# Where the joined weights of the cross attention are made: between the passes of the slot attention, not at the end of its third pass

## The chip, the cores and the metric

The kernel runs on all 8 cores of one Trainium2 chip. Every core does the whole slot attention of the first layer in its first two passes and only its own 128 rows of x after that. The time is that of the slowest core in device microseconds; a kernel's time is the median of its runs. Engines are called by their names in the profile: PE (TensorE; PEld its weight loads), DVE (VectorE), ACT (ScalarE), POOL (GpSimd), SP (the queue that issues DMAs).

## The reference, cut to what matters

```python
# first layer: slot attention, three passes over 6404 context rows
for _ in range(3):
    sn = rmsnorm(slots); q = sn @ Wq.T
    attn = softmax(q k^T * SCALE, over the slots); attn /= sum over the context
    slots = gru_cell(attn @ v, slots)
x = x + tanh(g) * slots
x = x + tanh(g) * ffn0(layernorm(x))           # 64 small experts
# second layer: cross attention, 16 heads of 64
q = x @ Wq; k, v = split(layernorm(context) @ Wkv)
out = softmax(q k^T / 8) v, heads side by side
x = x + tanh(g) * (out @ Wo)
x = x + tanh(g) * ffn1(x)                      # 8 experts
```

The second layer's weights can be joined ahead of it, head by head: Wk and Wq to one 128x128 matrix `wqk_h`, Wv and Wo to one 128x128 matrix `wvo`, for 16 heads. They depend on no activation. A further term, `o_const`, is the bias of the layernorm pushed through the sum over the heads of Wv Wo.

## The kernel before, in words

A **pass** (`it` = 0, 1, 2) goes over UT = 51 tiles of 128 context rows. For each tile PE makes the scores (six 512-column fp16 matmuls, lines 789 to 791) into a pair of PSUM banks, DVE takes a maximum (1109) and its negative (1112), ACT the exponentials (974) with their sum, DVE the reciprocal (1120), ACT the high part of the scaled row (980), DVE its low part `slot_vl` (1133 in passes 1 and 2), POOL the low part of the exponentials (1080); then PE adds the tile's values to the sums (812, 819, 826). Passes 1 and 2 do this for 1024 slots, pass 3 (`own`) for the core's own 128. Scores run LEAD = 3 tiles ahead.

**Between the passes** stands the GRU: gates on PE (851), sigmoids and tanh on ACT (1024, 1029, 1010), sums on DVE (1215, 1221, 1203, 1209), which write the new slots in two halves; then for each half a projection (243) and a mean of squares (247) on PE, Ln and Exp on ACT (262, 264), a scale on DVE (270), the high part on ACT (276), the low part on DVE (281), and the first scores (777, 778, 781). PE's order is written out by hand. Where it would wait it runs fillers: matmuls of zeros, 512 columns, by `keep_awake` (61) or by `zero_sums` (842), which also opens the PSUM accumulators in banks 4 to 6.

**The turned context rows** (`turn_ln`, 835 and 836) need two small matmuls per tile; 43 of them run in pass 2, in every step from 5 on, and 8 in pass 3, in steps 3, 9, ... 45. ACT copies each three steps later (960). In steps UT-5 and UT-4 PE waits until all 51 are copied.

**The joins** (`Joins`): `total` is 8 fp32 matmuls of 128 rows (171); `const` is one (177); `product(n)`, n = 0 to 3, is 8 fp32 matmuls of 64 rows each (188) into two banks, which are copied into `wvo` (n = 0, 1) and `wqk_h` (n = 2, 3) by `act_copy` (202) or `dve_copy` (217). All of it stands at the end of pass 3: `total` in step UT-3, `product(0)` in UT-2, `const` in UT-1, products 1 and 2 between the last values and the transposes of the averages (925), product 3 after the last gates. An fp32 matmul leaves two records in the trace. Their weights are loaded at the start of the kernel into a part of `w0`; when all products are made, SP loads the second half of the first FFN's weights over them (754).

The block of the slot attention ends when every engine has reached its end; the first FFN starts with its own norm after it.

Of the kernel before, what the change touches and what calls it, by code (L numbers as in the profile page):

```python
# [22 lines left out]
UT = -(-M // P)  # L23
# [120 lines left out]
class Joins:  # L144
# [5 lines left out]
    ROUNDS = (("vo", 0), ("vo", 1), ("qk", 0), ("qk", 1))  # L150
    BANKS = ((1, 3), (5, 7), (1, 3), (5, 7))
    SUM_BANK, CONST_BANK = 5, 7

# [14 lines left out]
    def total(self, pe):  # L168
        pe.wait_ge(self.loaded, 16 * 4)
# [9 lines left out]
    def product(self, pe, n):  # L179
        which, r = self.ROUNDS[n]  # L180
        lhs, rhs = (self.wv_t, self.wo) if which == "vo" else (self.wq_t, self.wk_t)
        if n >= 2:
            pe.wait_ge(self.copied[n - 2], 2)
        for s in range(INNER // P // 2):
# [471 lines left out]
def slot_attention(k, scope, sq, a):  # L656
# [10 lines left out]
    def cut(j):  # L667
# [19 lines left out]
    acc = [ps[:, ACC + i // 3, (D + 1) * (i % 3):(D + 1) * (i % 3) + D + 1] for i in range(TT)]  # L687
    AWAKE_OWN = 6
    AWAKE, AWAKE_GATES = 9, 10

# [11 lines left out]
    LN_TURNS = ({s: n for n, s in enumerate(LN_STEPS[0])}, {s: LN_COUNT[0] + n for n, s in enumerate(LN_STEPS[1])},  # L702
                {3 + 6 * n: LN_COUNT[0] + LN_COUNT[1] + n for n in range(LN_COUNT[2])})

# [40 lines left out]
    with nc.Block() as block:  # L745
# [11 lines left out]
        def _(pe):  # L757
            opening.tensor(pe)
            for it in range(NITER):
                n0, own = it * UT, own_only(it)  # L760
                if it:
                    sq.products(pe, it, 0, 2)
                    for h in range(2):
                        sq.mean_squares(pe, it, h, h)
                    sq.products(pe, it, 1, 3)

                def scores(j):
# [61 lines left out]
                def turn_ln(n):  # L829
# [3 lines left out]
                    if n >= 1:  # L833
                        pe.wait_ge(nt_done, n)
                    pe.matmul(ps[:, ln_bank(it), 0:P], k.n_rows[:, n, 0, :], k.ident_h[:, :], start=True, stop=True)
                    pe.matmul(ps[:, ln_bank(it), P:2 * P], k.n_rows[:, n, 1, :], k.ident_h[:, :], start=True, stop=True).then_inc(nt_ps, 1)
# [3 lines left out]
                def zero_sums():  # L840
                    for n in [i % (1 if own else 3) for i in range(AWAKE if it else 3)]:
                        pe.matmul(ps[:, ACC + n, :], k.zero_h[:, 0:P], k.zero_h[:, :], start=True, stop=False, skip_group_check=True)

                if it:
                    zero_sums()

# [19 lines left out]
                if not it:  # L866
# [3 lines left out]
                    pe.wait_ge(opening.w_copied, 2)  # L870
                    zero_sums()
                if own:
                    for j in range(UT + 1):
                        if j + LEAD < UT:
                            scores(j + LEAD)
                        if j >= 1:
                            early_gates(j - 1)
                            if j == UT - 2:
                                pe.wait_ge(exp_done, n0 + UT - 1)
                                joins.product(pe, 0)  # L880
                            values(j - 1)
                        turn_ln(ln_turn(it, j))
                        if j == UT - 5 or j == UT - 4:

                            pe.wait_ge(nt_done, UT)
                            keep_awake(k, pe, ln_bank(it), 1)
                        elif j == UT - 3:
                            joins.total(pe)
                        elif j == UT - 2:
                            keep_awake(k, pe, GR, 2)  # L890
                        elif j == UT - 1:
                            pe.wait_ge(exp_done, n0 + UT)
                            joins.const(pe)
                            keep_awake(k, pe, GR, 2)
                    pe.wait_ge(joins.const_copied, 1)
                    joins.product(pe, 1)
                    joins.product(pe, 2)
                else:
# [31 lines left out]
                for h in range(len(halves(it))):  # L930
# [5 lines left out]
                    gate(GN, 2, h, False, True, True).then_inc(n_ps, 1)  # L936
                if own:
                    joins.product(pe, 3)

                pe.wait_ge(z_ready, gates_before(it) + 1)  # L940
                keep_awake(k, pe, GZ, AWAKE_OWN if own else AWAKE_GATES)
            pe.wait_ge(slots_ready, 2 * NITER + 1)
# [3 lines left out]
        def _(act):  # L946
            opening.scalar(act)
            for it in range(NITER):
                n0, own = it * UT, own_only(it)
                if it:  # L950
                    act.preload_act_table_set("natural_log_exp_and_others")
                    sq.square_last(act, it)
                    sq.roots(act, it, (0, 1))
                    sq.highs(act, it)

                def turned_ln(n):
# [25 lines left out]
                if own:  # L982
                    for j in range(UT + 1):
# [4 lines left out]
                        turned_ln(ln_turn(it, j - 3))  # L988
                    for odd in range(2):
                        joins.act_copy(act, 0, odd)  # L990
                else:
# [28 lines left out]
                if own:  # L1020
                    joins.act_copy(act, 2, 0)
                for h, at in enumerate(halves(it)):
# [7 lines left out]
                    if h:  # L1030
                        act.activation(z_not[:, at], ps[:, GZ + h, 0:width], ACT.Sigmoid, bias=k.zbias_neg[:, :], scale=-1.0).then_inc(zn_act, 1)
                if own:
                    joins.act_copy(act, 2, 1)
                new(last, halves(it)[last])
            act.preload_act_table(ACT.Sqrt)
            for odd in range(2):
                joins.act_copy(act, 3, odd)

# [55 lines left out]
        def _(dve):  # L1094
            m_chain, g_chain = Chain(dve, m_dve), Chain(dve, g_dve)
            opening.vector(dve)
            for it in range(NITER):
                n0, own = it * UT, own_only(it)
                if own:
                    dve.tensor_scalar(joins.bias[:, :], k.o_bias[:, :].to_broadcast([P, D]), 1.0, None, ALU.mult).then_inc(joins.bias_ready, 1)  # L1100
                if it:
                    for h in range(2):
                        sq.scale(dve, it, h, 2 + h)
                    sq.lows(dve, it)

                def shift(j):
# [7 lines left out]
                def scaled(j):  # L1114
# [13 lines left out]
                    if not it:  # L1128
                        opening.vector_gap(dve, j)
                    turned_ln(ln_turn(it, j - 2))  # L1130
                    dve.wait_ge(rec_ready, n0 + j + 1)
# [52 lines left out]

                if own:
                    joins.dve_sum(dve)
                    joins.dve_const(dve)
# [4 lines left out]
                if own:  # L1192
                    for odd in range(2):
                        joins.dve_copy(dve, 1, odd)
                if not own:
# [36 lines left out]
class OwnNorm:  # L1232
# [23 lines left out]
    AWAKE = 8  # L1256
# [641 lines left out]
```

## Time and profile before

| what | value |
|---|---|
| median of 3 runs | 832.24 us (832.19 to 832.25) |
| the profiled execution | 832.17 us, span of its slowest core (core 3) 830.5 us |
| spans of the 8 cores | 825.9 to 830.5 us |
| mean granted clock of TensorE, by core | 0.996 to 0.998 |
| pass 1 meets pass 2 | about 174 to 198 us |
| pass 2 meets pass 3 | about 337 to 360 us |
| end of pass 3, last gates | about 430 to 446.6 us |
| first FFN | from 446.6 us on |

Times of the timeline are microseconds from the start of the core's span; a row says when an instruction began and how long it or the merged group took. A bracket says how long the engine had been idle before it, and which instruction's end it waited for; "issue" is idle time for which the profile shows no releaser.

### The profile page before, as it was taken

The numbers are of one execution on the slowest core, as the hardware profiler recorded it, in microseconds if no ns is written. First come the engines' busy times: TensorE is split into PE (matmuls) and PEld (weight loads), VectorE is DVE, ScalarE is ACT, GpSimd is POOL, SyncE is SP. The second block draws the span as 40 slices with busy tenths as digits, with TensorE's granted clock in tenths as the row PEclk, the third lists the DMA queues.
The fourth block names the chain that finished last, engine by engine and source line by source line (L and its number), as shares of the span: only waits on it lengthen the run. The fifth ranks groups of instructions, "written<-read, shape, count | busy, mean of one in ns | idle before, by whom it ended". The sixth has DMA issues, their size and how long they took to land. (4 is left out here: it accounts for less than half of the span.)

```text
span 830.5 us, 16776 instructions; the slowest of 8 cores (825.9 to 830.5 us)
## 1 busy us (share of the span) xinstructions
PE 803.9 (97%) x6157; PEld 489.2 (59%) x6157; DVE 558.3 (67%) x1215; ACT 475.4 (57%) x975; POOL 490.0 (59%) x603
## 2 busy tenths in 40 slices
PE   6899999999999999999999999999999999999998
PEld 3577677755777777445555766555444444444458
DVE  4889887767888888599984487783764466421133
ACT  3577777666666666689986645335334433444441
POOL 2788888835988888257860056445445555555630
PEclk8999999999999999999999999999999999999999
DMA  8800000000000000000005600000000000000000
GB/s 209 219 3 2 2 2 1 2 1 1 2 2 2 2 2 2 2 0 2 1 2 178 229 1 2 1 1 1 2 0 1 1 1 0 1 1 1 0 1 4
DMA packets 11410, 18.38 MB, mean 22 GB/s; under 512 B 960, under 2 KB 10688, under 8 KB 10816
## 3 DMA queue, kind: packets, MB, share of 16 engines
q1 hardware_dynamic: 11328, 17.32, 7.0%
q8 instruction: 48, 0.79, 0.4%
q14 instruction: 34, 0.28, 0.1%
HBM read 17.25 MB, written 0.07 MB: 21 GB/s over the span
## 5 line engine op out<-in xcount | busy, mean ns | idle before, releaser
L1776 POOL TENSOR_TENSOR x_exps_lo<-x_exps 128x512 f16<-128x512 f32 (+2 forms) x204 | 171.0, 841 | 180.5 <-ACT x_exps L1760 140.8
L1760 ACT ACTIVATE x_exps<-ps 128x512 f32<-128x512 f32 (+2 forms) x255 | 130.2, 512 | 181.3 <-PE ps L1690 180.9
L1080 POOL TENSOR_TENSOR slot_exps_lo<-slot_exps 128x1024 f16<-128x1024 f32 (+1 forms) x102 | 189.0, 1854 | 43.9 <-ACT slot_exps L974 43.2
L1109 DVE TENSOR_REDUCE slot_mx<-ps 128x1 f32<-128x1024 f32 x153 | 186.3, 1218 | 16.0 <-PE ps L791 13.2
L974 ACT ACTIVATE slot_exps<-ps,slot_nb 128x1024 f32<-128x1024 f32 x153 | 168.9, 1104 | 12.5 <-DVE slot_nb L1112 11.2
L1798 DVE TENSOR_REDUCE run_max<-ps 128x1 f32<-128x512 f32 (+1 forms) x208 | 130.2, 664 | 51.3 <-PE ps L1663 48.7
L789 PE MATMUL ps<-slot_qh,ctx_rms_t_hi 128*128 128x512 f16 x302 | 114.7, 380 | 5.1 <-ACT slot_exps L974 3.4
L980 ACT ACTIVATE slot_vh<-ctx_rows,slot_rec 128x129 f16<-128x129 f32 x153 | 61.7, 404 | 92.7 <-DVE slot_rec L1120 92.7
L790 PE MATMUL ps<-slot_ql,ctx_rms_t_hi 128*128 128x512 f16 x302 | 114.5, 379 | 0.0
L791 PE MATMUL ps<-slot_qh,ctx_rms_t_lo 128*128 128x512 f16 x302 | 114.5, 379 | 0.0
L1789 DVE TENSOR_TENSOR x_exps_lo<-x_exps 128x512 f16<-128x512 f32 (+1 forms) x51 | 33.3, 652 | 83.9 <-PE ps L1702 73.0
L1699 PE MATMUL ps<-x_exps,ctx_ln_rows 128*128 128x512 bf16 (+2 forms) x255 | 87.5, 343 | 0.0
L1700 PE MATMUL ps<-x_exps,ctx_ln_rows 128*128 128x512 bf16 (+2 forms) x255 | 87.1, 341 | 0.0
L1690 PE MATMUL ps<-q_shifted_hi,ctx_ln_t 128*128 128x512 f16 (+2 forms) x255 | 85.7, 336 | 0.0
L1702 PE MATMUL ps<-x_exps_lo,ctx_ln_rows 128*128 128x512 f16 (+2 forms) x255 | 85.3, 334 | 0.2 <-POOL x_exps_lo L1776 0.2
L1689 PE MATMUL ps<-q_shifted_lo,ctx_ln_t 128*128 128x512 f16 (+2 forms) x255 | 85.5, 336 | 0.0
L1688 PE MATMUL ps<-q_shifted_hi,ctx_ln_t 128*128 128x512 f16 (+2 forms) x255 | 85.3, 335 | 0.1
L1133 DVE SCALAR_TENSOR_TENSOR slot_vl<-ctx_rows,slot_rec,slot_vh 128x129 f16<-128x129 f32 x102 | 64.7, 635 | 26.7 <-ACT slot_vh L980 25.0
L819 PE MATMUL ps<-slot_vl,slot_exps 128*128 128x129 f16 x851 | 73.3, 221 | 1.4 <-DVE slot_vl L1133 1.3
L826 PE MATMUL ps<-slot_vh,slot_exps_lo 128*128 128x129 f16 x851 | 73.2, 221 | 1.1 <-POOL slot_exps_lo L1080 1.1
L812 PE MATMUL ps<-slot_vh,slot_exps 128*128 128x129 f16 x851 | 73.1, 221 | 0.0
L1663 PE MATMUL ps<-ctx_ln_t,q_hi 128*128 128x512 f16 (+1 forms) x208 | 69.3, 372 | 1.2 <-DVE run_max L1798 0.7
(262 smaller groups left out, 1200.8 us busy)
## 6 DMA issues: line engine op xcount, KB each, us to landing
ffn_w<-in_ffn_w SPq DMA_DIRECT2D x1, 6144.0 KB, 25.7
ffn_w<-in_ffn_w SPq DMA_DIRECT2D x1, 2176.0 KB, 13.6
ffn_w<-in_ffn_w SPq DMA_DIRECT2D x1, 2048.0 KB, 9.4
ctx_rows<-in_ctx SPq DMA_DIRECT2D x1, 1024.0 KB, 11.2
ctx_rows<-in_ctx SPq DMA_DIRECT2D x1, 896.0 KB, 10.8
ctx_rows<-in_ctx SPq DMA_DIRECT2D x1, 768.0 KB, 7.1
slot_w<-in_slot_w SPq DMA_DIRECT2D x1, 576.0 KB, 9.4
x_rows<-in_x SPq DMA_DIRECT2D x1, 512.0 KB, 7.4
```

Source lines behind the costliest of these rows:

```text
L789: pe.matmul(o, k.pth[:, tile(j)], qh[:, half(h)], start=True, stop=False)
L790: pe.matmul(o, k.pth[:, tile(j)], ql[:, half(h)], start=False, stop=False)
L791: ins = pe.matmul(o, k.ptl[:, tile(j)], qh[:, half(h)], start=False, stop=True)
L974: act.activation(e[:, j % R, :].rearrange("p (h n) -> p h n", h=2), ps[:, b:b + 2, :], ACT.Exp, bias=nb[:, j % R, :], accum_out=sums[:, j ...
L1080: pool.tensor_tensor(el[:, q, at], e[:, q, at], top(e[:, q, at]), ALU.subtract).then_inc(el_ready, 1)
L1109: m_chain(dve.tensor_reduce(mx[:, q, :], ps[:, b:b + 2, :], AX.XY, ALU.max))
L1690: pe.matmul(o, k.n_t[:, j, 1, :], qh[:, b, w], start=False, stop=True).then_inc(s_ready, 1)
L1699: pe.matmul(o, k.n_rows[:, j, 0, :], eh, start=j == 0, stop=False)
L1700: pe.matmul(o, k.n_rows[:, j, 1, :], eh, start=False, stop=False)
L1760: act.activation(e[:, u % R, 0:w], ps[:, u % NSB, 0:w], ACT.Exp).then_inc(exp_done, 1)
L1776: pool.tensor_tensor(el[:, q, 0:w], e[:, q, 0:w], top(e[:, q, 0:w]), ALU.subtract).then_inc(pool_low, 1)
L1798: dve.tensor_reduce(runmax[:, h, g:g + 1], ps[:, bank(use), 0:keys], AX.X, ALU.max).then_inc(side_free, 1)
```

## The change

The four products move from the end of pass 3 to the two places between passes: after the gates of pass 1 products 0 and 1, after those of pass 2 products 2 and 3, each pair in place of seven of the ten fillers there. The first of a pair waits until DVE has multiplied the first half by z_not (`nz_ready`), the second until DVE's last read of the gate banks (`rh_ready`). The even one of each pair is copied by DVE ahead of its scales, the odd one by ACT after the high parts. `total` moves to the first of these places, where 9 zero matmuls stood (in the second place 9 fillers stand there). `zero_sums` becomes 3 matmuls (1 in pass 3) and moves behind the first three scores; `const` follows it in pass 2, and DVE copies it in step 0 ahead of that step's low part. The end of pass 3 keeps fillers only: 3 in each of steps UT-3 to UT-1 and 6 in the last. The 8 turns of pass 3 go to every fifth step (3, 8, ... 38), and PE's wait for their copies moves from step UT-5 to UT-3. The load of the second half of `w0` has nothing new in it, but its condition is met after product 3.

```diff
-    BANKS = ((1, 3), (5, 7), (1, 3), (5, 7))
-    SUM_BANK, CONST_BANK = 5, 7
+    BANKS = ((6, 7), (4, 5), (6, 7), (4, 5))
+    SUM_BANK, CONST_BANK = 7, 7
...
-                {3 + 6 * n: LN_COUNT[0] + LN_COUNT[1] + n for n in range(LN_COUNT[2])})
+                {3 + 5 * n: LN_COUNT[0] + LN_COUNT[1] + n for n in range(LN_COUNT[2])})
...
                     sq.products(pe, it, 1, 3)
+                    pe.wait_ge(joins.copied[2 * it - 2], 2)
+                    if it == 1:
+                        joins.total(pe)
+                    else:
+                        keep_awake(k, pe, Joins.SUM_BANK, AWAKE)
...
-                    for n in [i % (1 if own else 3) for i in range(AWAKE if it else 3)]:
+                    for n in range(1 if own else 3):
...
-                if it:
-                    zero_sums()
...
-                    zero_sums()
+                else:
+                    pe.wait_ge(joins.copied[2 * it - 1], 2)
+                zero_sums()
+                if it == 1:
+                    joins.const(pe)
                 if own:
                     for j in range(UT + 1):
...
-                            if j == UT - 2:
-                                pe.wait_ge(exp_done, n0 + UT - 1)
-                                joins.product(pe, 0)
                             values(j - 1)
                         turn_ln(ln_turn(it, j))
-                        if j == UT - 5 or j == UT - 4:
+                        if j >= UT - 3:
                             pe.wait_ge(nt_done, UT)
-                            keep_awake(k, pe, ln_bank(it), 1)
-                        elif j == UT - 3:
-                            joins.total(pe)
-                        elif j == UT - 2:
-                            keep_awake(k, pe, GR, 2)
-                        elif j == UT - 1:
-                            pe.wait_ge(exp_done, n0 + UT)
-                            joins.const(pe)
-                            keep_awake(k, pe, GR, 2)
-                    pe.wait_ge(joins.const_copied, 1)
-                    joins.product(pe, 1)
-                    joins.product(pe, 2)
+                            keep_awake(k, pe, ln_bank(it), 3 if j < UT else AWAKE_LAST)
...
+                pe.wait_ge(z_ready, gates_before(it) + 1)
                 if own:
-                    joins.product(pe, 3)
-
-                pe.wait_ge(z_ready, gates_before(it) + 1)
-                keep_awake(k, pe, GZ, AWAKE_OWN if own else AWAKE_GATES)
+                    keep_awake(k, pe, GZ, AWAKE_OWN)
+                else:
+                    keep_awake(k, pe, GZ, 3)
+                    pe.wait_ge(nz_ready, gates_before(it) + 1)
+                    joins.product(pe, 2 * it)
+                    pe.wait_ge(rh_ready, gates_before(it) + 2)
+                    joins.product(pe, 2 * it + 1)
...
                     sq.highs(act, it)
+                    for odd in range(2):
+                        joins.act_copy(act, 2 * it - 1, odd)
...
             act.preload_act_table(ACT.Sqrt)
-            for odd in range(2):
-                joins.act_copy(act, 3, odd)
...
                 if it:
+                    for odd in range(2):
+                        joins.dve_copy(dve, 2 * it - 2, odd)
                     for h in range(2):
                         sq.scale(dve, it, h, 2 + h)
                     sq.lows(dve, it)
+                if it == 1:
+                    joins.dve_sum(dve)
...
                     if not it:
                         opening.vector_gap(dve, j)
+                    elif j == 0:
+                        joins.dve_const(dve)
```

The other copies at the end of pass 3 (`act_copy` of 0 and 2, `dve_copy` of 1, `dve_sum`, `dve_const`) go as well, and the bias of `const` is spread (`join_bias`, one DVE instruction) ahead of pass 2, not pass 3. AWAKE_OWN stays 6.

## Rows read from the trace of the kernel before

**Rows 1.** Page, part 1: busy time of each engine, its share, instructions.
```profile
PE 803.9 (97%) x6157; PEld 489.2 (59%) x6157; DVE 558.3 (67%) x1215; ACT 475.4 (57%) x975; POOL 490.0 (59%) x603
```

**Rows 2.** Timeline, passes 1 to 2: start, duration, engine, line, tiles, count, [idle before].
```profile
183.76 0.70 DVE L1203 TENSOR_TENSOR ps<-ps,slot_exps_lo 128x512 f32<-128x512 f32 x1
...
183.77 2.32 PE L61 MATMUL ps<-zero_h 128*128 128x512 f16 x10
...
185.93 1.02 PE L243 MATMUL ps<-slots_t,slot_wqk 128*128 128x512 f32 x2
...
186.82 2.25 PE L247 MATMUL ps<-slot_exps,mean_w 128*128 128x512 f32 x4
...
187.98 0.69 ACT L262 ACTIVATE slot_exps<-ps,eps_1e 128x512 f32<-128x512 f32 x1
...
189.36 0.75 DVE L270 SCALAR_TENSOR_TENSOR slot_exps<-ps,win_scaled,slot_exps 128x512 f32<-128x512 f32 x1 [2.13 <-ACT slot_exps L264]
```

**Rows 3.** Timeline, start of pass 2; last row: L1133's min/median/max ns.
```profile
194.68 1.11 ACT L974 ACTIVATE slot_exps<-ps,slot_nb 128x1024 f32<-128x1024 f32 x1 [2.66 <-DVE slot_nb L1112]
...
195.94 0.10 PEld L789 LDWEIGHTS ps<-slot_qh,ctx_rms_t_hi 128*128 128x128 f16 x1 [1.94 <-ACT slot_exps L974]
...
195.96 1.89 POOL L1080 TENSOR_TENSOR slot_exps_lo<-slot_exps 128x1024 f16<-128x1024 f32 x1 [9.20 <-ACT slot_exps L974]
...
196.63 1.38 DVE L1133 SCALAR_TENSOR_TENSOR slot_vl<-ctx_rows,slot_rec,slot_vh 128x129 f16<-128x129 f32 x1 [0.55 <-ACT slot_vh L980]
...
L1133 DVE SCALAR_TENSOR_TENSOR slot_vl<-ctx_rows,slot_rec,slot_vh x102: 336/698/2074, 30.6 to 335.8; 128x129 f16<-128x129 f32 x102
```

**Rows 4.** Timeline: the joined products where they stand now.
```profile
434.04 2.00 PE L171 MATMUL ps<-ffn_w 128*128 128x128 f32 x16
...
438.08 0.44 PE L177 MATMUL ps<-wvo_sum,join_bias 128*128 128x128 f32 x2
...
438.55 0.29 DVE L210 TENSOR_SCALAR o_const<-ps 128x128 f32<-128x128 f32 x1 [0.92 <-PE ps L177]
...
439.27 2.06 PE L188 MATMUL ps<-ffn_w 64*128 64x128 f32 x32
...
440.48 1.41 DVE L217 TENSOR_SCALAR wvo<-ps,cols_sb 128x512 f32<-128x512 f32 x2 [0.36 <-PE ps L188]
```

**Rows 5.** Timeline of the end of pass 3.
```profile
431.96 0.39 PE L61 MATMUL ps<-zero_h 128*128 128x512 f16 x1 [1.74 <-ACT ctx_ln_t L960]
...
433.69 1.23 DVE L1109 TENSOR_REDUCE slot_mx<-ps 128x1 f32<-128x1024 f32 x1 [1.89 <-PE ps L791]
...
435.13 1.12 ACT L974 ACTIVATE slot_exps<-ps,slot_nb 128x1024 f32<-128x1024 f32 x1 [1.83 <-DVE slot_nb L1112]
...
436.74 0.70 DVE L1147 SCALAR_TENSOR_TENSOR slot_vl<-ctx_rows,slot_rec,slot_vh 128x129 f16<-128x129 f32 x2 [0.20 <-ACT slot_vh L980]
...
439.38 0.16 DVE L1177 TENSOR_SCALAR slot_den<-ps 128x1 f32<-128x1 f32 x1 [0.53 <-PE ps L826]
...
441.25 0.33 PE L925 MATMUL ps<-ident,slot_exps 128*128 128x128 f32 x1
```

**Rows 6.** Timeline of the last gates and the end of the block.
```profile
444.33 0.29 DVE L1209 TENSOR_TENSOR slots_t<-ps,slot_exps 128x128 f32<-128x128 f32 x1
...
445.21 0.27 PE L943 MATMUL ps<-ident,slots_t 128*128 128x128 f32 x1
...
445.27 1.08 ACT L202 ACTIVATE wqk_heads<-ps 128x512 f32<-128x512 f32 x2
...
445.53 0.35 DVE L1228 SCALAR_TENSOR_TENSOR x_rows<-ps,tanh_gates,x_rows 128x128 f32<-128x128 f32 x1 [0.90 <-PE ps L943]
```

**Rows 7.** Page, part 6, and timeline of the first FFN: the second load.
```profile
ffn_w<-in_ffn_w SPq DMA_DIRECT2D x1, 2048.0 KB, 9.4
...
453.59 0.30 PEld L1296 LDWEIGHTS ps<-ffn_w,x_own_t 128*128 128x128 f32 x2 [0.32 <-issue]
```

**Rows 8.** Busy time of each engine in one stretch, PEclk, DMA share, GB/s.
```profile
10.00:15.00 5.00, 1.17 (x6) 1.03 (x7) 3.87 (x31) 2.68 (x8) 1.75 (x4) 0.64 0.96 220
```

More of the change, by code:

```diff
@@ L168, in total @@
     def total(self, pe):
-        pe.wait_ge(self.loaded, 16 * 4)
         for c in range(INNER // P):
@@ L183, in product @@
             pe.wait_ge(self.copied[n - 2], 2)
+        else:
+            pe.wait_ge(self.loaded, 16 * 4)
         for s in range(INNER // P // 2):
@@ L687, in slot_attention @@
     acc = [ps[:, ACC + i // 3, (D + 1) * (i % 3):(D + 1) * (i % 3) + D + 1] for i in range(TT)]
-    AWAKE_OWN = 6
-    AWAKE, AWAKE_GATES = 9, 10
+    AWAKE_OWN, AWAKE_LAST = 6, 6
+    AWAKE = 9
     OWN_CUT = UT - 3
@@ L834, in turn_ln @@
                         pe.wait_ge(nt_done, n)
+                    else:
+                        pe.wait_ge(joins.const_copied, 1)
                     pe.matmul(ps[:, ln_bank(it), 0:P], k.n_rows[:, n, 0, :], k.ident_h[:, :], start=True, stop=True)
@@ L870, in _ @@
                     pe.wait_ge(opening.w_copied, 2)
-                    zero_sums()
+                else:
+                    pe.wait_ge(joins.copied[2 * it - 1], 2)
+                zero_sums()
+                if it == 1:
+                    joins.const(pe)
                 if own:
@@ L936, in _ @@
                     gate(GN, 2, h, False, True, True).then_inc(n_ps, 1)
+                pe.wait_ge(z_ready, gates_before(it) + 1)
                 if own:
-                    joins.product(pe, 3)
-                pe.wait_ge(z_ready, gates_before(it) + 1)
-                keep_awake(k, pe, GZ, AWAKE_OWN if own else AWAKE_GATES)
+                    keep_awake(k, pe, GZ, AWAKE_OWN)
+                else:
+                    keep_awake(k, pe, GZ, 3)
[3 more added lines that the diff above has]
+                    joins.product(pe, 2 * it + 1)
             pe.wait_ge(slots_ready, 2 * NITER + 1)
@@ L988, in _ @@
                         turned_ln(ln_turn(it, j - 3))
-                    for odd in range(2):
-                        joins.act_copy(act, 0, odd)
                 else:
@@ L1019, in _ @@
                     act.activation(u_t[:, at], ps[:, GN + h, 0:width], ACT.Copy).then_inc(ut_sb, 1)
-                if own:
-                    joins.act_copy(act, 2, 0)
                 for h, at in enumerate(halves(it)):
@@ L1031, in _ @@
                         act.activation(z_not[:, at], ps[:, GZ + h, 0:width], ACT.Sigmoid, bias=k.zbias_neg[:, :], scale=-1.0).then_inc(zn_act, 1)
-                if own:
-                    joins.act_copy(act, 2, 1)
                 new(last, halves(it)[last])
             act.preload_act_table(ACT.Sqrt)
-            for odd in range(2):
-                joins.act_copy(act, 3, odd)
         @block.gpsimd
@@ L1098, in _ @@
                 n0, own = it * UT, own_only(it)
-                if own:
+                if it == 1:
                     dve.tensor_scalar(joins.bias[:, :], k.o_bias[:, :].to_broadcast([P, D]), 1.0, None, ALU.mult).then_inc(joins.bias_ready, 1)
                 if it:
+                    for odd in range(2):
+                        joins.dve_copy(dve, 2 * it - 2, odd)
                     for h in range(2):
@@ L1104, in _ @@
                     sq.lows(dve, it)
+                if it == 1:
+                    joins.dve_sum(dve)
                 def shift(j):
@@ L1183, in averages @@
                         dve.tensor_scalar(n_t[:, tile(i)], acc[i][:, 0:D], den[:, 1, i:i + 1], None, ALU.mult).then_inc(u_dve, 1)
-                if own:
-                    joins.dve_sum(dve)
-                    joins.dve_const(dve)
                 denominators(0)
@@ L1191, in _ @@
                 averages(0)
-                if own:
-                    for odd in range(2):
-                        joins.dve_copy(dve, 1, odd)
                 if not own:
```

## The prediction, made before the change was run

> **What bounds the kernel now.** I read the page first: PE is busy for 97% of the span [rows 1], but in the two places where passes meet and at the end of pass 3 much of that is filler, so the share says nothing there. What counts is the dependent chain, so I read the timeline of all engines through these three places and asked of each instruction which end came last before it.
>
> Between the passes the chain is GRU half 0, new slots, projection, mean of squares, Ln, Exp, Ln, Exp, scale, high, low, first scores, maximum. ACT runs it without a pause once Ln of half 0 has begun at 187.98 [rows 2]. DVE stands idle for 2.13 us before its first scale [rows 2]; ACT for 2.66 us before the first exponentials, PE for 1.94 us before the third scores [rows 3]. At the end of pass 3 PE is the bound, and by work that the slot attention doesn't need: first it waits 1.74 us for the copy of the last turned tile (line 960), which makes DVE's last maximum 1.89 us late and ACT's last exponentials 1.83 [rows 5]; then `total` and product 0 lie between the last values, products 1 and 2 before the transposes, product 3 before the end [rows 4 to 6]. So both what is moved away and what it meets where it goes have to be costed.
>
> **Prices of the joins.** Products 1 and 2 are 32 records in 2.06 us, of which 439.27 to 441.25, 1.98 us, passes until PE takes the next work [rows 4, 5]: 0.99 us a product. `total` takes 2.00 us, `const` 0.44, DVE's pair of copies 1.41, its copy of `const` 0.29 [rows 4]; a pair on ACT 1.08 [rows 6]. A filler is (2.32 - 0.38)/9 = 0.216 us, taking a single one as 0.38 (0.39 in [rows 5]).
>
> **Each place between passes: +0.65 us, twice.** The ten fillers end at 183.77 + 2.32 = 186.09, the projection of half 0 starts at 185.93, the mean of squares at 186.82, and Ln at 187.98 [rows 2]. The mean starts when the projection has streamed (two records, about 0.43 us each: 1.02 less a tail of 0.16, an estimate from the overlap of the rows), so a late projection is a late Ln: no slack. In the new order three fillers end by 184.4, PE waits until DVE has multiplied half 0 (183.76 + 0.70 = 184.46), and the two products then take 1.98 us: PE is free at about 184.53 + 1.98 = 186.5. The projection moves from 185.93 to 186.5 or 186.7, +0.58 to +0.77; I take +0.65. The second place has the same order and lengths, so the same again: +1.3. Bounds: +0.3 each if weight loads run ahead further than here, +0.8 each from the weight load, which would move from just before 185.93 to 186.5.
>
> What else goes there costs nothing, by the following covers. DVE's pair of copies (1.41) and the bias lie in its idle 2.13 us, which grows by 0.65. ACT's pair (1.08, or at most the 1.41 of DVE) lies in its idle 2.66. `total` (2.00) takes the place of nine fillers (9 x 0.216 = 1.94). `dve_sum` (as `const`'s copy, 0.29) lies after the low parts while PE makes the last of the first scores. If DVE's cover were gone, each copy would cost 0.7 us on the chain.
>
> **Step 0 of pass 2: +0.8 us.** Here the change adds a wait on DVE: the copy of `const` stands in its queue ahead of the low part of tile 0 (1133), and behind that stands the maximum of tile 2. When is `const` made? PE starts the third scores at 195.94 [rows 3], their six matmuls take 6 x 0.216 = 1.3, three zero matmuls 0.65, `const` 0.44: until 198.35 or so, and the copy until about 198.7, in the clock of before. The low part started at 196.63 and took 1.38 us, to 198.01 [rows 3]. Its shortest is 0.336 us [rows 3], and it ended right after POOL's low part of the exponentials (195.96 + 1.89 = 197.85) [rows 3], so it was held by POOL and will not be so long again: new end 199.05 to 199.2, +1.05 to +1.2. The values of tile 0 on PE wait for it, and the maximum too. PE and DVE both have small idle pieces in the first steps that take up some of this: I book +0.8. Bounds: +0.4 (half or more is taken up), and +1.9 more if POOL's next 1.89 us instruction gets in ahead of the low part.
>
> The Trainium skill (SBUF — State Buffer, section "SBUF: two separate sides") says that VectorE and GpSimd share a port pair under an exclusive lock, held for the whole instruction, for DVE instructions with two SBUF inputs as well. By that rule the trace agrees: 1.38 us where POOL was running, 0.336 at the shortest. With the rule the low part can also lose to POOL's next instruction, as in the upper bound just named.
>
> In pass 3 the single zero matmul (0.22) lies in PE's wait for the exponentials of tile 0. Turns at every fifth step are the same 8 turns; ACT has small gaps in each step, and I see no sum there: 0, bounds 0 and +0.3 (half of eight copies in the shorter kind of step, some 0.08 each).
>
> **End of pass 3: -3.55 us up to the transposes.** Without the wait for line 960 the last maximum starts 1.98 us earlier (433.69 to 431.71, its own idle of 1.89 and a bit), and the last exponentials at 433.15, also -1.98. DVE's last two low parts end at 437.44 now [rows 5] and at 435.46 then. PE's order is then values of UT-2 at about 435.2, three fillers (0.65), the early gate (some 0.3), the last values: end about 436.5, against 439.34 now (just before DVE's 439.38 [rows 5]): -2.85. From there the averages need DVE until 437.3 (439.38 to 440.12 now, the same length), and PE runs six fillers (1.3 us) until about 437.7. So the transposes move from 441.25 [rows 5] to 437.7: -3.55. Bounds: -3.0 (the fillers or the low parts 0.5 later), -3.9 (the averages alone set it).
>
> **Last gates to the end of the block: -0.95 us.** ACT loses one copy ahead of the sigmoid (0.1). Product 3 is gone, so the six fillers are over before the slots are ready (444.33 + 0.29 = 444.62), and the final transpose comes at 444.8, not 445.21; DVE's last instruction ends at 445.4, not 445.88 [rows 6]. The block now ends with ACT's two copies, 445.27 + 1.08 = 446.35 [rows 6]; these are gone, and DVE is last: 446.35 - 445.4 = 0.95. Bounds: -0.5 and -1.1.
>
> **First FFN: -0.3 us.** The second half of its weights is issued after product 3, at 444.07, and takes 9.4 us [rows 7]: 453.5. PE's loads that need it begin at 453.59 after 0.32 us of idle [rows 7]. Issued in pass 3 instead, it has long landed. Bounds: -0.32 and 0 (the idle is PE's own).
>
> **Sum.** +1.3 + 0.8 - 3.55 - 0.95 - 0.3 = -2.7 us. The profiled execution took 832.17 us (its span of 830.5 and 1.7 around it), as good as the median of 832.24. From this 832.24 - 2.7 = 829.5 us, -0.32%.
>
> **Rivals.** 0.2% (1.7 us) is about what a measurement of this kernel can tell from no change.
> *A. The forecast*, 829.5, own range 828.6 to 830.4: 0.66.
> *B. The places between passes cost more and eat most of it.* POOL's 1.89 us instruction ahead of DVE's low part in step 0 (+1.9), or a chain of PE and DVE in pass 2 that keeps the whole delay and copies that come late on the path (+0.7 each). Place: steps 0 to 2 of pass 2. For it: DVE's low part is seen held by POOL for a microsecond. Against: POOL's short instructions stand just then, and DVE got in between two of them at 198.01 now. It gives 829.5 + 1.9 = 831.4: within 0.2%. 0.17.
> *C. The stall at the end isn't the chain's.* If DVE's last maximum and the values come no earlier than now, since something else (PE's own pace of scores) is as late, only the products' time is won: 2.7 - 1.98 = 0.7, giving 831.5. For it: PE is nearly full in pass 3. Against: DVE's idle of 1.89 us ends by those very scores. 0.06.
> *D. The other side: the clock falls at the end of pass 3.* With the 41 dense fp32 matmuls of the joins replaced by fillers with gaps between them, TensorE may be granted 1.2 GHz. The one stretch of this trace with a lower mean, 10 to 15 us, has PE busy for 1.17 of 5 us and PEclk 0.64 [rows 8]. At the lower level, half of the full 2.4 GHz, PE's work in the last gates and the first FFN would take double. It turns the sign as soon as the clock is low for 2.7 us of such work, and a stretch of 6 us would give 829.5 + 6 = 835.5. Against: PE's longest gaps there would be some 0.7 us by my times, and the mean clock of 0.996 leaves room for some 3.3 us of low clock in all (0.004 x 830), of which [rows 8] alone are 1.8 (0.36 x 5), in spite of the present stall of 1.74 us. 0.05.
> *E. The gain is larger:* the products cost less than a filler's room and PE's slack takes up the delay in pass 2 (+0.7 in all, not +2.1), 828.1: 0.06.
>
> **Range and chances.** 828.3 to 831.3 holds A, half of E and most of B and C. Faster by over 0.2% (below 830.6): A less a small upper tail, and E: 0.72. Within: B and C mostly: 0.21. Slower: D and a doubled B: 0.07.
>
> **What the changed profile would show.** Projection of half 0 (243) 0.6 us later after the gates' last read, Ln (262) with it; DVE's copies ahead of the scales with idle time left before 270; `const`'s copy at DVE in step 0 with an idle of over 2 us before it, the maximum of tile 2 about 1.1 us later than now relative to the first exponentials; no idle before the last maximum of pass 3; 3.5 us less from there to the transposes; the block's end set by DVE. Wrong would be: Ln unmoved, or a low part in step 0 of 2 us, or a PEclk below 1.00 after 430 us.

## The result: 828.47 us, and the profile after

The changed kernel took 828.47 us, median of 5 runs (828.43 to 828.94), beside 832.25 us (832.19 to 832.62, 5 runs) for the kernel before on the same chip: ratio 0.9955, 95% interval 0.9940 to 0.9969. Forecast were 829.5 us and a range of 828.3 to 831.3. The range held the time; the likeliest case's own range, 828.6 to 830.4, was missed by 0.1 us. The profiled execution took 828.8 us, 3.4 less than that of before (832.17).

To see where it went I read the starts of the same marks in the timelines of cores 0 to 3 and subtracted them. Each number below is the median of the four cores; unless a range is given, they agree within 0.06 us. In some executions, whatever the kernel, some cores are granted a lower clock for a long stretch, and all times and stages below leave these executions or cores out (in the first four experiments they were always cores 4 to 7, so stages of cores 0 to 3 stand there alone).

| stage | before | after | difference |
|---|---|---|---|
| averages of pass 1 to Ln of half 0 | 13.36 | 13.90 | +0.54 |
| that Ln to the averages of pass 2 | 149.79 | 150.48 | +0.69 |
| averages of pass 2 to Ln | 13.36 | 13.90 | +0.54 |
| that Ln to the first maximum of pass 3 | 5.24 | 5.24 | 0 |
| first to last maximum of pass 3 | 77.28 | 75.44 | -1.84 |
| last maximum to the averages | 5.69 | 4.88 | -0.81 |
| averages to the transposes | 1.88 | 1.09 | -0.79 |
| transposes to the first FFN | 5.41 | 4.39 | -1.02 |
| first FFN | 21.65 (21.47 to 21.94) | 21.47 | -0.18 |
| rest, cross attention included | 362.00 | 361.66 | -0.34 |

The sum is -3.21 us. The first FFN of the core that ended last before took 21.82, so on that core it is -3.4, the difference of the two profiled executions.

The timeline of the changed kernel between passes 1 and 2 (core 1; start, duration, engine, line, tiles, count, idle before), to be held against [rows 2]:
```profile
183.74 0.81 PE L61 MATMUL ps<-zero_h 128*128 128x512 f16 x3
...
184.49 2.06 PE L189 MATMUL ps<-ffn_w 64*128 64x128 f32 x32
...
186.47 1.12 PE L244 MATMUL ps<-slots_t,slot_wqk 128*128 128x512 f32 x2
...
187.25 1.40 DVE L218 TENSOR_SCALAR wvo<-ps,cols_sb 128x512 f32<-128x512 f32 x2
187.44 1.88 PE L248 MATMUL ps<-slot_exps,mean_w 128*128 128x512 f32 x4
...
188.50 0.69 ACT L263 ACTIVATE slot_exps<-ps,eps_1e 128x512 f32<-128x512 f32 x1 [0.62 <-PE ps L248]
...
189.88 0.75 DVE L271 SCALAR_TENSOR_TENSOR slot_exps<-ps,win_scaled,slot_exps 128x512 f32<-128x512 f32 x1 [1.22 <-ACT slot_exps L265]
```
The products follow the fillers and the gates' multiplication without a gap, the projection comes as they end, and Ln now waits 0.62 us for the mean of squares: PE sets it. DVE's pair of copies lies in its idle, of which 1.22 us is left.

Step 0 of pass 2, against [rows 3]:
```profile
195.19 1.11 ACT L977 ACTIVATE slot_exps<-ps,slot_nb 128x1024 f32<-128x1024 f32 x1 [1.50 <-DVE slot_nb L1111]
...
197.75 0.81 PE L850 MATMUL ps<-zero_h 128*128 128x512 f16 x3
...
198.40 0.38 PE L176 MATMUL ps<-wvo_sum,join_bias 128*128 128x128 f32 x2
...
198.82 0.29 DVE L211 TENSOR_SCALAR o_const<-ps 128x128 f32<-128x128 f32 x1 [2.23 <-PE ps L176]
...
199.03 0.43 DVE L1134 SCALAR_TENSOR_TENSOR slot_vl<-ctx_rows,slot_rec,slot_vh 128x129 f16<-128x129 f32 x1
199.26 1.94 POOL L1075 TENSOR_TENSOR slot_exps_lo<-slot_exps 128x1024 f16<-128x1024 f32 x1
199.37 1.21 DVE L1108 TENSOR_REDUCE slot_mx<-ps 128x1 f32<-128x1024 f32 x1
199.51 0.45 PEld L825 LDWEIGHTS ps<-slot_vl,slot_exps 128*128 128x128 bf16 x8 [0.45 <-DVE slot_vl L1134]
```
DVE stands 2.23 us until `const` is there, with the low part and the third maximum queued behind its copy; the low part gets in 0.23 us ahead of POOL's long instruction.

The end of pass 3 and the last gates, against [rows 5, 6]:
```profile
433.56 1.20 DVE L1108 TENSOR_REDUCE slot_mx<-ps 128x1 f32<-128x1024 f32 x1
...
434.98 1.11 ACT L977 ACTIVATE slot_exps<-ps,slot_nb 128x1024 f32<-128x1024 f32 x1
...
436.58 0.70 DVE L1148 SCALAR_TENSOR_TENSOR slot_vl<-ctx_rows,slot_rec,slot_vh 128x129 f16<-128x129 f32 x2 [0.20 <-ACT slot_vh L983]
...
438.18 0.22 PE L832 MATMUL ps<-slot_vh,slot_exps_lo 128*128 128x129 f16 x1
...
438.43 0.16 DVE L1178 TENSOR_SCALAR slot_den<-ps 128x1 f32<-128x1 f32 x1 [1.15 <-PE ps L832]
...
439.53 0.27 PE L920 MATMUL ps<-ident,slot_exps 128*128 128x128 f32 x1
...
442.89 0.33 PE L944 MATMUL ps<-ident,slots_t 128*128 128x128 f32 x1
443.25 0.35 DVE L1223 SCALAR_TENSOR_TENSOR x_rows<-ps,tanh_gates,x_rows 128x128 f32<-128x128 f32 x1 [0.42 <-PE ps L944]
```
The last maximum and exponentials have no idle before them any more (1.89 and 1.83 us in [rows 5]), and 443.25 + 0.35 is the end of the block. The starts are only 0.1 to 1.7 us earlier than in [rows 5], because pass 3 begins 1.8 us later: that is what the two places and step 0 of pass 2 cost (0.54 + 0.69 + 0.54). The differences of stages are what counts.

### The profile page after: what moved, and what is told of

It reads as the page before. It is cut to its first block and busy times, and to the rows that moved or that the text cites. A ratio compares the mean times of both kernels' runs of the same rounds, so it can differ in the third digit from the quotient of the medians.

```text
span 827.1 us, 16761 instructions; the slowest of 8 cores (823.6 to 827.1 us)
## 1 busy us (share of the span) xinstructions
PE 804.0 (97%) x6147; PEld 489.2 (59%) x6147; DVE 558.1 (67%) x1217; ACT 473.6 (57%) x973; POOL 490.2 (59%) x603
```

## The experiments

**Turns at every fifth step, alone**, in the kernel before:
```diff
-                {3 + 6 * n: LN_COUNT[0] + LN_COUNT[1] + n for n in range(LN_COUNT[2])})
+                {3 + 5 * n: LN_COUNT[0] + LN_COUNT[1] + n for n in range(LN_COUNT[2])})
```


> The kernel before with one line changed: the 8 turns of pass 3 in steps 3, 8, ... 38. Joins and all waits stay. If the 1.74 us wait of PE for the last turned copy is part of the chain that ends the pass, PE's dense work behind it (scores, total, products) moves forward as a whole: 832.24 - 1.9 = 830.3 us, last maximum to transposes unchanged at 7.56 us, first to last maximum of pass 3 down from 77.3 to 75.4. If PE's own work is the bound there and the wait only took slack (rival): 832.2, no change.

First to last maximum of pass 3 went from 77.28 to 75.31, the stage after it from 5.69 to 6.02 where no change was expected; no other stage moved but the first FFN, which differs from core to core in both: -1.6 us from the averages of pass 1 to the end. So the wait for the last turned tile was the chain's. The same kernel was timed once more, on another chip:

> The kernel before with the turns of pass 3 at every fifth step and nothing else, now for its time over whole runs. Theory (the wait for the last turned tile was on the path): the stages of the first such run add up to -1.6 us against the kernel before (-1.96 from first to last maximum of pass 3, +0.3 from there to the averages), so the time is about 832.0 - 1.6 = 830.4 us and the ratio about 0.998. Rival (the wait was not the chain's, or what it gives is handed back in later stages or by another core that ends last): within 0.4 us of the kernel before. The averages come about 1.6 us earlier after the first maximum of pass 3 by the theory, and by the rival as well, so here the whole time decides.

830.32 us (829.69 to 832.63, 9 executions) beside 831.78 (831.23 to 833.20, 15), ratio 0.9983 (0.9973 to 0.9992), with the same stages (75.30, 6.02). Its timeline (core 1, columns as before):
```profile
431.00 1.22 DVE L1109 TENSOR_REDUCE slot_mx<-ps 128x1 f32<-128x1024 f32 x1
...
431.69 2.00 PE L171 MATMUL ps<-ffn_w 128*128 128x128 f32 x16
...
433.62 1.16 PE L188 MATMUL ps<-ffn_w 64*128 64x128 f32 x16
...
436.92 2.06 PE L188 MATMUL ps<-ffn_w 64*128 64x128 f32 x32
437.02 0.16 DVE L1177 TENSOR_SCALAR slot_den<-ps 128x1 f32<-128x1 f32 x1 [0.53 <-PE ps L826]
...
438.90 0.33 PE L925 MATMUL ps<-ident,slot_exps 128*128 128x128 f32 x1
```
No idle ahead of the last maximum; what is left between it and the transposes is the products. One line of the change gives 1.5 of its 3.8 us.

**Turns at every sixth step again**, in the changed kernel:
```diff
-                {3 + 5 * n: LN_COUNT[0] + LN_COUNT[1] + n for n in range(LN_COUNT[2])})
+                {3 + 6 * n: LN_COUNT[0] + LN_COUNT[1] + n for n in range(LN_COUNT[2])})
```


> The changed kernel with the turns of pass 3 put back to steps 3, 9, ... 45, with PE's wait for their copies left in step UT-3. Theory: the wait now stands behind the values of tile UT-4, whose low parts come later than the last copy (433.8 against 434.2 us in the changed kernel's trace), so the steps themselves are worth nothing and what counted was that the wait moved from step UT-5: 828.5 (+0.0 to +0.3 for the last copy on ACT just ahead of exponentials). Rival, that the fifth steps removed the stall: 828.5 + 1.9 = 830.4.

Nothing: 75.47 against 75.44 from first to last maximum, 4.92 against 4.88 in the stage after it, 652.53 against 652.47 from the averages of pass 1 to the end. In the changed kernel the wait for the turned tiles stands at UT-3, behind all scores; where it stands there, every sixth step is in time. So the stall was an early wait and a late turn together: in the kernel before the turns alone remove it, and in the changed kernel it stays away without them. The wait's new place alone, in the kernel before, was not run.

**Zero matmuls and `const` ahead of the third scores**, in the changed kernel:
```diff
+                    if it and j == LEAD - 1:
+                        pe.wait_ge(joins.copied[2 * it - 1], 2)
+                        zero_sums()
+                        if it == 1:
+                            joins.const(pe)
...
-                else:
-                    pe.wait_ge(joins.copied[2 * it - 1], 2)
-                zero_sums()
-                if it == 1:
-                    joins.const(pe)
+                    zero_sums()
```


> The changed kernel with the zero matmuls and const placed ahead of the third scores of passes 2 and 3, where PE stands idle for 1.94 us, instead of behind them. Theory: the copy of const then waits for nothing when DVE comes to it, and the delay in step 0 of pass 2 goes: Ln of half 0 to the averages of pass 2 back from 150.47 to 149.8 us, 828.5 - 0.7 = 827.8. Rival, that the small steps of pass 2 make up or lose this anyway: no change.

```profile
191.55 0.81 PE L850 MATMUL ps<-zero_h 128*128 128x512 f16 x3
...
192.20 0.39 PE L176 MATMUL ps<-wvo_sum,join_bias 128*128 128x128 f32 x2
...
193.22 0.27 DVE L211 TENSOR_SCALAR o_const<-ps 128x128 f32<-128x128 f32 x1
...
195.15 1.21 DVE L1109 TENSOR_REDUCE slot_mx<-ps 128x1 f32<-128x1024 f32 x1
```
In this timeline (core 0) `const` is made and copied in PE's and DVE's wait for the first exponentials, the copy has no idle before it, and the third maximum is 4.69 us behind the first again (4.69 before, 5.64 after). Pass 2 gets back to 149.77; 651.9 to the end, -0.6, as pass 3 takes 0.1 more. So all of pass 2's +0.69 came from where these matmuls stood. The edit moves PE's own time for them (1.2 us) away from the first values as well as DVE's wait for `const`, and doesn't tell the two apart.

**The second product of each place moved from ahead of the projection to ahead of the first scores:**
```diff
+                    pe.wait_ge(rh_ready, gates_before(it - 1) + 2)
+                    joins.product(pe, 2 * it - 1)
...
-                    pe.wait_ge(rh_ready, gates_before(it) + 2)
-                    joins.product(pe, 2 * it + 1)
```


> The changed kernel with the odd product of each pair behind the second projection (ahead of total or of the nine fillers), so that only one product, 0.99 us, stands ahead of the first projection. Theory: the projection of half 0 is back at its old time, Ln 0.55 us earlier in both places, but PE has 0.99 us more to do ahead of the first scores, where it had about 0.2 to 0.4 us of room: the averages to the first maximum grow by 0.4 to 0.7, and the net is -0.2 to +0.3 for each place: 828.5 (828.0 to 829.1). Rival, that the products between cost nothing where they stand: +0.7 in each place, 829.9. Rival, that PE's room ahead of the scores is large: -1.1, 827.4.

Ln came back to 13.36 at both places, but the first maximum fell behind it from 5.24 at both to 6.35 and 6.42 (core 0, the first place):
```profile
187.66 1.16 PE L189 MATMUL ps<-ffn_w 64*128 64x128 f32 x16
...
190.64 0.38 PE L785 MATMUL ps<-slot_qh,ctx_rms_t_hi 128*128 128x512 f16 x1
...
192.14 1.23 DVE L1108 TENSOR_REDUCE slot_mx<-ps 128x1 f32<-128x1024 f32 x1 [1.00 <-PE ps L789]
```
In this timeline `total` and the product keep PE until the first scores, and DVE waits 1.00 us for them. 653.7, +1.3 us: about +0.6 a place, where at most +0.3 was expected. PE has no room there beyond what `total` already fills. In the second place nine fillers stand where `total` stands in the first, and they stayed; whether the product would fit there in place of some of them was not run.

**The even products made twice** (their matmuls issued again into the same banks, the result unchanged):
```diff
+        if n % 2 == 0:
+            self.matmuls(pe, n)
+        self.matmuls(pe, n).then_inc(self.ps_ready, 1)
```


> The changed kernel with the even product of each pair computed twice (the same 8 matmuls again, the same result), so 3 x 0.99 us of work stand ahead of the first projection. Theory, no slack there: averages to Ln of half 0 grows from 13.90 to 14.89 us in each place, +2.0 in all, 830.5. Rival, that the 0.54 us paid per place is not the products' time but the wait for nz_ready or a copy: no growth, 828.5.

Averages to Ln went from 13.90 to 14.79 at both places, all else stayed; 830.08 us (829.58 to 830.81), ratio to the kernel before 0.9981 (0.9968 to 0.9994). 0.89 of the 0.99 us of a third product comes out: there is no slack in front of the projection.

**The second load of the FFN's weights late**, in the changed kernel (a wait of SP for the last gates' z, ahead of its issue):
```diff
+            sp.wait_ge(z_ready, gates_before(LAST) + 1)
```


> The changed kernel, but SP issues the load of the second half of the first FFN's weights only after z of pass 3 is ready, about 2.6 us ahead of the FFN's first filler, as in the kernel before. If that load is what PE waited for in the first FFN, the stretch from FFN start to its last DVE instruction goes from 21.47 back to 21.8 us (it was 21.47 to 21.94 on the cores before): +0.3. Rival, the shorter FFN has another cause: 21.47, no change.

First FFN 21.76 (21.48 to 22.07) against 21.47 on all four cores, 829.05 us (828.80 to 829.32), ratio 0.9969 (0.9955 to 0.9982). The term of the load is real, and its size differs from core to core.

**No fillers from UT-3 on**, in the changed kernel:
```diff
-                            keep_awake(k, pe, ln_bank(it), 3 if j < UT else AWAKE_LAST)
+                            keep_awake(k, pe, ln_bank(it), 0)
```


> The changed kernel without its 3 + 3 + 3 + 6 fillers at the end of pass 3. The last values wait for fillers from 437.28 (low parts ready) to 438.1, and the transposes for fillers from 439.25 to 439.53. Theory: last maximum to averages' start falls from 4.88 to 4.1 us, from there to the transposes from 1.09 to 0.85, in all -1.0, and PE's idle pieces stay under a microsecond, so the clock stays: 828.5 - 1.0 = 827.5. Rival, the fillers hold the clock: it falls below 1.00 after 434 us and the last gates and the first FFN (now 4.4 and 21.5 us) grow by more than 1 us: 829.5 or more.

The busy times of this kernel by stretches of core 4 (PE, PEld, DVE, ACT, POOL, then the granted clock, DMA share, GB/s):
```profile
428.00:434.00 6.00, 4.78 (x30) 2.32 (x28) 5.86 (x15) 5.79 (x13) 4.21 (x9) 1.00 0.01 1
434.00:440.00 6.00, 4.26 (x22) 3.17 (x22) 2.12 (x8) 3.77 (x8) 0.40 (x1) 0.69 0.00 0
440.00:443.00 3.00, 2.97 (x8) 0.96 (x7) 0.94 (x4) 1.75 (x3) 0.72 (x2) 0.50 0.00 0
443.00:450.00 7.00, 5.89 (x20) 2.65 (x20) 4.35 (x16) 3.27 (x6) 0.10 (x1) 0.99 0.65 225
```
The clock goes to 0.50, that is to 1.2 GHz, and the timeline shows what it costs:
```profile
437.65 0.45 PE L920 MATMUL ps<-ident,slot_exps 128*128 128x128 f32 x1 [0.93 <-DVE slot_exps L1184]
...
438.47 1.65 PE L856 MATMUL ps<-slot_exps_lo,slot_wvi 128*128 128x128 f32 x6
440.15 2.74 PE L61 MATMUL ps<-zero_h 128*128 128x512 f16 x6
```
The six products and six fillers took 0.94 and 1.47 us in the changed kernel; 0.93 us is PE's longest idle there. All eight cores have such a fall, which begins between 431 and 437 us. On cores 2 to 7 the stages before the transposes are shorter (4.32 to 4.80 and 0.89), but transposes to FFN went from 4.39 to between 5.21 and 6.15; the FFN itself stayed at 21.47, except on core 6, where the low clock reaches into it (23.14). From the averages of pass 1 to the end that is 653.0 to 653.6 us (core 6: 655.1) against 652.5, and the fastest execution took 829.95 us. My theory of -1.0 us was wrong: these fillers hold the clock, and the gain of the shorter stages is less than what its loss takes. With the early `const` as well it was the same:

> The changed kernel with both the zeros and const ahead of the third scores and no fillers at the end of pass 3. The two gains lie in different stretches and should add: 652.48 - 0.6 - 1.0 = 650.9 us from the averages of pass 1 to the end, 826.9 us in all. If the clock falls without fillers, it shows here as in the run without them.

Transposes to FFN 5.46 to 6.15 on cores 2, 3, 6 and 7, the FFN 21.47, and 652.6 to 653.0 us to the end, where the early `const` with its fillers took 651.9.

**Few fillers**: the early `const`, and 3, 3, 0 and 5 fillers instead of 3, 3, 3 and 6:
```diff
-                            keep_awake(k, pe, ln_bank(it), 3 if j < UT else AWAKE_LAST)
+                            keep_awake(k, pe, ln_bank(it), 3 if j < UT - 1 else 0 if j < UT else 5)
```


> Zeros and const ahead of the third scores, and at the end of pass 3 fillers only where PE has nothing to do: 3 in steps UT-3 and UT-2 as in the changed kernel, none in UT-1 (there they delay the last values, whose inputs are ready 0.8 us earlier), 5 in the last. Theory: last maximum to the averages 4.88 to 4.25 us, averages to transposes 1.09 to 0.95, and the clock stays at 1.00, since PE's idle pieces are no longer than in the changed kernel: 651.9 - 0.75 = 651.15 us from the averages of pass 1 to the end, 827.0 in all. Rival: these fillers hold the clock as well; then the last gates grow above 5 us and the FFN above 21.5, as where all were gone.

The granted clock in the same stretches (core 0):
```profile
434.00:440.00 6.00, 4.91 (x33) 2.89 (x33) 3.31 (x11) 4.65 (x9) 1.08 (x3) 1.00 0.00 0
440.00:443.00 3.00, 2.39 (x13) 1.04 (x11) 1.49 (x5) 2.28 (x4) 0.72 (x2) 1.00 0.00 0
```
Full clock, 4.32 us from the last maximum to the averages (4.88) and 0.88 to the transposes (1.09), 651.1 to the end; 827.69 us (826.73 to 828.79), ratio 0.9945 (0.9932 to 0.9959). Of the fillers at the end, three lay on the path for 0.56 us and a fourth for 0.21, and none of the four was needed for the clock.

**One product a place, two at the end of pass 3**: the early `const`; products 0 and 1 between the passes, product 2 at UT-3 and product 3 behind the last values, where the fillers stood. The banks and the copies go with them (not shown):
```diff
+                            if j == UT - 3:
+                                pe.wait_ge(exp_done, n0 + UT - 2)
+                                joins.product(pe, 2)
+                            elif j == UT - 2:
+                                keep_awake(k, pe, GZ + 1, 2)
+                            elif j == UT:
+                                joins.product(pe, 3)
...
-                    joins.product(pe, 2 * it)
-                    pe.wait_ge(rh_ready, gates_before(it) + 2)
-                    joins.product(pe, 2 * it + 1)
+                    joins.product(pe, it)
```


> As the run with zeros and const early, but one product only between passes (which its trace hides), and the other two at the end of pass 3 in place of fillers: one in step UT-3, one behind the last values, where PE waits for the averages; 2 fillers in UT-2, none in UT-1. Theory: Ln of half 0 back to 13.36 us after the averages in both places (-1.08), the last values without fillers ahead (-0.65), the transposes at their old distance of about 1.1, the block's end unchanged (4.39): 651.9 - 1.7 = 650.2 us from the averages of pass 1 to the end, 826.1 in all. Rival: the copies of products 2 and 3 meet the sigmoids and the averages' copy on ACT and DVE as in the kernel before, and the last gates grow from 4.39 to 5 us or more: 827.

```profile
183.91 1.16 PE L189 MATMUL ps<-ffn_w 64*128 64x128 f32 x16
...
185.10 1.13 PE L244 MATMUL ps<-slots_t,slot_wqk 128*128 128x512 f32 x2
...
187.38 0.69 ACT L263 ACTIVATE slot_exps<-ps,eps_1e 128x512 f32<-128x512 f32 x1
...
432.09 1.16 PE L189 MATMUL ps<-ffn_w 64*128 64x128 f32 x16
...
435.52 1.16 PE L189 MATMUL ps<-ffn_w 64*128 64x128 f32 x16
```
In its timeline (core 1) Ln has no idle before it; averages to Ln is 13.36 at both places, last maximum to averages 4.32, to the transposes 0.99, from there to the FFN 4.44 (4.39), 650.1 to the end. So the copies at the end cost 0.05 us there, not the 0.6 or more of the rival. 826.03 us (825.74 to 827.35), ratio 0.9931 (0.9919 to 0.9943): the best version. By its stages it is 2.3 us below the changed kernel; the two were not timed on the same chip, and by their ratios to the kernel before it is 2.0.

**Two more small writes of DVE ahead of pass 3**, in the kernel before:
```diff
-        pe.wait_ge(self.bias_ready, 1)
+        pe.wait_ge(self.bias_ready, 3)
...
+                    for n in range(2):
+                        dve.tensor_scalar(joins.sum[:, :], k.o_bias[:, :].to_broadcast([P, D]), 1.0, None, ALU.mult).then_inc(joins.bias_ready, 1)
+                        dve.wait_ge(joins.bias_ready, n + 1)
```


> The kernel before with two more DVE instructions (a 128x128 write that nobody reads) ahead of pass 3, where DVE has 2 us of idle time. It is for the 0.34 us by which the stretch from the first FFN's end to the kernel's end became shorter in the changed kernel (362.00 to 361.66), although nothing in it was edited. The changed kernel's DVE has two instructions more by then. If DVE's instruction count moves an idle piece there, the stretch becomes 361.7 here; rival, it has another cause: 362.0. The rest as in the kernel before.

The rest of the program took 361.66 us, not 362.00, in code that neither edit touches. DVE's timeline in the cross attention (core 3), first of the kernel before, then of this one:
```profile
581.10 0.74 DVE L1808 SCALAR_TENSOR_TENSOR o_const<-ps,o_rec,o_const 128x128 f32<-128x128 f32 x2
582.34 0.69 DVE L1798 TENSOR_REDUCE run_max<-ps 128x1 f32<-128x512 f32 x1 [0.50 <-DVE o_const L1808]
```
```profile
582.33 0.74 DVE L1811 SCALAR_TENSOR_TENSOR o_const<-ps,o_rec,o_const 128x128 f32<-128x128 f32 x2
583.21 0.69 DVE L1801 TENSOR_REDUCE run_max<-ps 128x1 f32<-128x512 f32 x1
```
One pause of DVE that no other engine ends, 0.50 us before, is 0.14 here (582.33 + 0.74 to 583.21), as in the changed kernel, which has the same two instructions more (1217 against 1215). The whole was slower all the same, 833.11 against 831.62 us in one run each, and the reason is at the end of pass 3 (timeline, then stretch, first of core 1, then of core 4):
```profile
428.12 0.39 PE L61 MATMUL ps<-zero_h 128*128 128x512 f16 x1 [2.16 <-ACT ctx_ln_t L960]
...
431.09 2.76 PE L171 MATMUL ps<-ffn_w 128*128 128x128 f32 x16
430.00:434.00 4.00, 4.00 (x27) 3.59 (x27) 2.78 (x9) 1.85 (x4) 0.40 (x1) 0.67 0.00 0
```
```profile
428.93 0.39 PE L61 MATMUL ps<-zero_h 128*128 128x512 f16 x1 [2.15 <-ACT ctx_ln_t L960]
430.00:434.00 4.00, 4.00 (x42) 3.42 (x40) 2.38 (x7) 2.11 (x5) 0.40 (x1) 1.00 0.00 0
```
On all eight cores PE waits 2.15 or 2.16 us for the copy of the last turned tile, not 1.74 [rows 5]. On cores 0 to 3 and 5 the granted clock then falls (0.57 to 0.76 between 430 and 434 us), with `total` at 2.76 us on core 1 instead of 2.00 [rows 4], and these cores need 656.7 to 657.5 us from the averages of pass 1 to the end. On cores 4, 6 and 7, after the same wait, it stays at 1.00, and they need 655.15 to 655.65. In the kernel before no core loses it. So a wait 0.4 us longer than the stall that the change removes cost the clock on five cores of eight; it is seen in a single execution.

## Why the prediction was nearly right

**Places between the passes**, forecast +0.65 each: +0.54 each. The mechanism holds to the row: PE free at 186.47 against the 186.5 forecast, Ln later by as much, all covers for the copies there. The lower of the two ends I had named (+0.58) was already a little high; I had let the projection start 0 to 0.2 us behind the products, and it starts with their end. For the covers themselves there is only the timeline; no run takes a copy away.

**Step 0 of pass 2**, forecast +0.8: +0.69. The copy of `const` and the wait of over 2 us are as forecast; the third maximum comes +0.94 late where about 1.1 was forecast, and the next steps give back 0.25. The low part took 0.43 us and wasn't held by POOL, so rival B's upper case didn't come, but by 0.23 us only. By the rule of the Trainium skill (SBUF — State Buffer, section "SBUF: two separate sides") the one that starts first holds the ports for its whole instruction. The rows agree as far as they go: DVE's low part was first and took 0.43 us, not the 1.38 of [rows 3]; POOL's took 1.94, not 1.89, though it began before the low part had ended.

**End of pass 3**, forecast -3.55: -3.44 (-1.84, -0.81, -0.79). The stall was the chain's, as the fifth steps alone show, so rival C is out. The forecast put 1.98 of it ahead of the last maximum; it was 1.84.

**Turns at every fifth step**, forecast 0 for themselves: 0.06 at most in the changed kernel. But the prediction laid the gain to neither edit: it didn't say that the fifth steps alone would remove the stall from the kernel before, or that the changed kernel would do without them.

**Last gates**, forecast -0.95: -1.02. **First FFN**, forecast -0.3: -0.18 on the median of four cores and -0.35 on the slowest, and the late load brings 0.6 back on two of four cores and nothing on the others.

**What no term held**: -0.34 us in the cross attention, in code that the change leaves alone. Two more instructions of DVE well ahead of it do the same in the kernel before (362.00 to 361.66), and the changed kernel has two more; how they do it stays open. With it the sum is -3.2 and not -2.9, and it is the largest part of the difference between 829.5 and 828.5. The misses of the terms themselves (-0.22 in the two places, -0.11 in step 0, +0.11 at the end of pass 3, -0.07 and +0.12 behind it) partly cancel, to -0.17; that the sum came so close is in part luck. The remaining 0.4 to 0.6 us lies between one profiled execution and the median, and I leave it open.

**The clock**, rival D: in the changed kernel it is 1.00 on all eight cores in each stretch from 428 to 470 us, so it didn't fall. But 0.05 was argued from the room that the mean clock leaves, and one reading in it is off: 10 to 15 us is not the one stretch with a lower mean, as 15 to 20 us has 0.67 on the same core. The kernels without fillers and, on five of its cores, the one with two more writes lost the clock. The rival was nearer than its chance said.

## What to carry to other kernels

A wait that stands in the middle of an engine's dependent work has two ends, the producer's turn and the wait's place; try each alone before paying for both. Work put into a place of fillers is free only as far as PE really had nothing to do there: here the first product of a place cost nothing (13.36 us from the averages to Ln with it and without), the second 0.54 us and a third 0.89 of its 1 us, while at the end of the last pass two products cost 0.15 us together beside the few fillers that they replaced. And fillers are to be taken out a few at a time with the granted clock in view: four of the fifteen were on the path and useless, and without all fifteen the clock was lost. How many of the other eleven it needs was not run.

## What the runs showed of the hardware

With the 15 fillers of the end of pass 3 gone, the granted clock fell to 0.50 on all eight cores, although PE's longest idle there was 0.93 us, and the stage from the transposes to the FFN took 5.21 to 6.15 us instead of 4.39; with 11 of them it stayed at 1.00. An idle of 2.15 us in otherwise dense work was followed by the lower clock on five cores and by the full clock on three, in one execution; one of 1.74 us by the full clock on all eight. Two more instructions on DVE, over 200 us earlier, shortened a pause of the same engine by 0.36 us in unchanged code, with no other engine as its releaser; what makes that pause stays open.
